# Mixture-of-experts loops on one core: VectorE's order of splits and results, and SyncE's order of loads

## The chip, the cores and the metric

The kernel runs on one NeuronCore of a Trainium2 chip (trn2). The metric is the device time of one execution in microseconds (us). The kernel before takes 2752.91 us, the median of three runs (2750.89 to 2754.65). The engines are named as in the profile: PE (TensorE, with PEld for its weight loads), DVE (VectorE), ACT (ScalarE), POOL (GpSimd) and SP (SyncE, which here only issues DMAs). A name with q behind it (SPq, DVEq, POOLq) is the sequencer of that engine.

## The reference, cut to what matters

Eight images of 1024 tokens are embedded, get a class token, and pass an attention layer and a transformer layer whose feed-forward part is a mixture of 64 experts with two experts for each token. The change touches only the experts, which compute this (E is 64 experts, C is 512 slots of each, H is 128, F is 512):

```python
buf = jnp.zeros((E, C, H), x2.dtype).at[ef, posc].add(tok)
h = jax.nn.gelu(jnp.einsum('ech,ehf->ecf', buf, w1) + b1[:, None, :])
y = jnp.einsum('ecf,efh->ech', h, w2) + b2[:, None, :]
ys = y[ef, posc] * (gf * keep)[:, None]
moe_out = ys.reshape(T, TOPK, H).sum(axis=1).reshape(B, S, H)
return x + moe_out
```

## The kernel before, in words

Attention and routing come first and end near 2180 us of the span; POOL has by then scattered each token's row, with four routing columns behind its 128 values, into the slots of its two experts in device memory (`slots_in`, line 1347). Then the expert loops run over 64 experts, two to an iteration, one for each of two sets of buffers (`i` is 0 or 1). Each engine has its own program, written out by hand, and waits on semaphores; an engine runs its own instructions strictly in the order of its program.

- **SP** (lines 420 to 436) loads, in one iteration, the slots (line 426, tile N) and up weights (429, tile nT) of experts 2g and 2g+1, and then the down weights (434, tile ctxT) and the output bias (436, tile x2w) of both. A load waits until the expert two before it has freed the buffer: the slots when PE has transposed them (`tp`) and DVE has copied the routing columns (`mc`), the up weights when DVE has split them (`ws`), the down weights when PE has used them (`yp`) and DVE has taken the result (`yo`).
- **PE** has four steps, in the order of lines 707 to 719. `turn_slots` (684) transposes the 512 rows into psX, once the slots have landed and DVE has emptied psX of the expert before. `up` (692 to 694) makes the hidden layer in four banks of ps, with three matmuls for each bank, since rows and weights are each split into a high and a low part; it waits for DVE's splits (`xt`, `ws`) and, bank by bank, for ACT. `down` (702) makes 32 matmuls into a bank of its own for each i, after ACT's last activation, the down weights' landing and the older result in that bank.
- **ACT** (874 to 881) applies gelu to the four banks of each expert; a table load stands at the first activation of each iteration.
- **DVE** has two steps. `take_slots` (1193 to 1204) copies the routing columns (1196), splits the rows out of psX (1198, 1200) and splits the up weights (1202, 1204). `take_down` (1206 to 1223) waits for the down-projection, makes indices and gates out of the routing columns (1213 to 1215, 1219, 1220), adds the bias to the result (1216) and multiplies by the gates (1222).
- **POOL** (1398 to 1419) sends each expert's result to `shares` with four indirect DMAs (1403). `sent` waits for these to land and then counts up `ysf`, which `take_down` of two experts later waits for; as POOL's program has it, `sent` of an expert stands behind the sends of the next one.

The order of DVE in an iteration, and of PE, is this:

```python
take_slots(2 * g, g, 0)          # DVE, lines 1229 to 1232
take_down(2 * g - 1, g - 1, 1)
take_slots(2 * g + 1, g, 1)
take_down(2 * g, g, 0)

turn_slots(2 * g, g, 0)          # PE, lines 713 to 718
down(2 * g - 1, g - 1, 1)
turn_slots(2 * g + 1, g, 1)
up(2 * g, g, 0)
up(2 * g + 1, g, 1)
down(2 * g, g, 0)
```

After the loops SP loads both shares of each image, DVE adds them to the residual, and SP stores the output.

Of the kernel before, what the change touches and what calls it, by code (L numbers as in the profile page):

```python
# [7 lines left out]
ALU = mybir.AluOpType  # L8
# [8 lines left out]
P = 128  # L17
D = 128
# [7 lines left out]
E = 64  # L26
# [100 lines left out]
def build(nc, x, cls_tok, pe, tokW, wq1, wk1, wv1, bq1, bk1, bv1, wo1, bo1,  # L127
# [3 lines left out]
    with ctx:  # L131
# [6 lines left out]
        def sem(name):  # L138
# [139 lines left out]
            wa0 wa1 wb0 wb1 bb0 bb1 xi0 xi1 tp xt xh wh ws hp gl yp yo yst0 yst1 done  # L278
            tick mc mk blank kept yl0 yl1 yl2 yl3 yl4 yl5 yl6 yl7 both whole out ysf""".split()
        s = {n: sem("s_" + n) for n in names}  # L280
# [41 lines left out]
        def _(sp):  # L322
# [96 lines left out]
            sp.wait_ge(s["scat"], 16 * B * NT * TOPK)  # L419
            with sp.Fori(0, E // 2) as g:  # L420

                for i in range(2):
                    e = 2 * g + i
                    sp.wait_ge(s["tp"], e + 1)
                    sp.wait_ge(s["mc"], e + 1)
                    sp.dma_start(xflat[i], slots_in[bass.ds(e * CAP, CAP), :].rearrange("(p c) d -> p (c d)", p=P)
                                 ).then_inc(s["xi%d" % i], 16)
                    sp.wait_ge(s["ws"], e + 1)
                    sp.dma_start(w1t[i], w1[bass.ds(e * D, D), :]).then_inc(s["wa%d" % i], 16)
                for i in range(2):  # L430
                    e = 2 * g + i
                    sp.wait_ge(s["yp"], e + 1)
                    sp.wait_ge(s["yo"], e + 1)
                    sp.dma_start(w2t[i], w2[bass.ds(e * P, P), :].rearrange("p (f d) -> p f d", d=D)).then_inc(
                        s["wb%d" % i], 16)
                    sp.dma_start(b2t[i], b2[bass.ds(e, 1), :].broadcast_to([P, D])).then_inc(s["bb%d" % i], 16)

            for i in range(2):
# [446 lines left out]
        def _(dve):  # L885
# [307 lines left out]
            def take_slots(e, g, i):  # L1193

                dve.wait_ge(s["tp"], e + 3)
                dve.tensor_copy(meta[:, i, :, :], xin[i][:, :, D:ROW]).then_inc(s["mc"], 1)
                dve.wait_ge(s["hp"], FC * (e + 1))
                dve.tensor_copy(xh[i], psX[:, :]).then_inc(s["xh"], 1)  # L1198
                dve.wait_ge(s["xh"], e + 1)
                dve.tensor_tensor(xl[i], psX[:, :], xh[i].bitcast(F32), ALU.subtract).then_inc(s["xt"], 1)  # L1200
                dve.wait_ge(s["wa%d" % i], 16 * g + 16)
                dve.tensor_copy(w1h[i], w1t[i]).then_inc(s["wh"], 1)  # L1202
                dve.wait_ge(s["wh"], e + 1)
                dve.tensor_tensor(w1l[i], w1t[i], w1h[i].bitcast(F32), ALU.subtract).then_inc(s["ws"], 1)  # L1204

            def take_down(e, g, i):
                dve.wait_ge(s["yp"], e + 3)
                dve.wait_ge(s["bb%d" % i], 16 * g + 16)
                dve.wait_ge(s["ysf"], e + 1)
                dve.wait_ge(s["mc"], e + 3)  # L1210
                row, g0, g1, first = (meta[:, i, :, j] for j in range(4))
                this = iota1[:, bass.ds(e, 1)]
                dve.tensor_scalar(part[:, 0, :], first, this, float(TOT), ALU.not_equal, ALU.mult)  # L1213
                dve.scalar_tensor_tensor(part[:, 1, :], first, this, g0, ALU.is_equal, ALU.mult)  # L1214
                dve.scalar_tensor_tensor(part[:, 2, :], first, this, g1, ALU.not_equal, ALU.mult)
                dve.tensor_tensor(yout[i], ps[:, 4 + i, :].rearrange("p (c d) -> p c d", d=D),  # L1216
                                  b2t[i].unsqueeze(1).broadcast_to([P, SC, D]), ALU.add).then_inc(s["mk"], 1)
                dve.wait_ge(s["mk"], 2 * e + 1)
                dve.scalar_tensor_tensor(oidx[:, i, :], row, OUT_OF_BOUNDS, part[:, 0, :], ALU.add, ALU.add)
                dve.tensor_tensor(og[:, i, :], part[:, 1, :], part[:, 2, :], ALU.add).then_inc(s["mk"], 1)  # L1220
                dve.wait_ge(s["mk"], 2 * e + 2)
                dve.tensor_tensor(yout[i], yout[i], og[:, i, :].unsqueeze(2).broadcast_to([P, SC, D]),  # L1222
                                  ALU.mult).then_inc(s["yo"], 1)

            take_slots(0, 0, 0)
            take_slots(1, 0, 1)
            take_down(0, 0, 0)
            with dve.Fori(1, E // 2) as g:
                take_slots(2 * g, g, 0)
                take_down(2 * g - 1, g - 1, 1)  # L1230
                take_slots(2 * g + 1, g, 1)
                take_down(2 * g, g, 0)
            take_down(E - 1, E // 2 - 1, 1)

# [10 lines left out]
        def _(pool):  # L1245
# [4 lines left out]
            pool.sem_inc(s["x2f"], 1)  # L1250
            pool.sem_inc(s["ysf"], 2)
            last_slot = pool.to_reg(SLOTS - 1)
# [154 lines left out]

            def sent(g, i):
                pool.wait_ge(s["yst%d" % i], 16 * SC * g + 16 * SC)
                pool.sem_inc(s["ysf"], 1)  # L1410

            pool.wait_ge(s["blank"], 16 * TOPK * TOT // CAP)
            send(0, 0)
            with pool.Fori(0, E // 2 - 1) as g:
                send(2 * g + 1, 1)
                sent(g, 0)
                send(2 * g + 2, 0)
                sent(g, 1)
            send(E - 1, 1)

# [62 lines left out]
```

## Time and profile before

| what | us |
|---|---|
| median of the three runs | 2752.91 |
| the profiled execution, its own time | 2761.72 |
| its span | 2759.9 |
| ahead of the first even down-projection | 2193.28 |
| from there to the last even down-projection | 509.87 |
| behind it | 56.75 |

The profile shows one execution. A row of the timeline has the start in us from the span's start, the duration, the engine, the line, the operation, the tile written and the tiles read, with shapes and count; in brackets stands how long the engine was idle before it and what ended that. A matmul's duration reaches past the start of the next one, since they are pipelined. A row of the waits has the waiting engine and line, whom it waited for, the total, the number of times and the longest. The landing of a DMA is the time from its issue until its data have arrived, as minimum, median and maximum over the issues of a line.

### The profile page before, as it was taken

What the parts mean: (1) busy time and instruction counts of PE and PEld (TensorE: products, weight loads), DVE (VectorE), ACT (ScalarE), POOL (GpSimd) and SP (SyncE); (2) the same over time, 40 slices, a digit from 0 to 9 for tenths busy, and PEclk for the clock granted to TensorE, in tenths of its full rate; (3) what the DMA queues carried; (4) which work ended last, traced back from release to release, by engine and by line L of the source; (5) the groups of instructions that cost most, each with busy time, mean ns of one, the idle gap of its engine ahead of it and who ended that gap; (6) DMA issues with size and microseconds to landing.
All of it is one profiled execution on the core that took longest, in us unless ns stands there. A gap on an engine that the chain in (4) does not pass through costs nothing. (4 is left out here: it accounts for less than half of the span.)

```text
span 2759.9 us, 60144 instructions
## 1 busy us (share of the span) xinstructions
PE 2346.5 (85%) x17992; PEld 1267.1 (46%) x17992; DVE 1970.8 (71%) x4809; ACT 1627.7 (59%) x3289; POOL 831.0 (30%) x1230
## 2 busy tenths in 40 slices
PE   3879999898899999899999989899995398888982
PEld 2333333343333344343434434333342388888882
DVE  1768788888878788887878787887872255555555
ACT  1357777666677777666777767677772143334330
POOL 2032110324310122514011252401024455555552
PEclk9989999999999999998999999899995699999996
DMA  1354202122211212121212212120202233334335
GB/s 37 69 150 119 48 19 52 35 51 46 42 37 26 48 24 50 31 49 30 52 28 37 48 38 48 19 37 13 48 2 57 61 115 107 110 109 127 119 107 211
DMA packets 116565, 169.44 MB, mean 61 GB/s; under 512 B 32231, under 2 KB 68203, under 8 KB 116288
## 3 DMA queue, kind: packets, MB, share of 16 engines
q1 hardware_dynamic: 95488, 130.37, 20.8%
q0 software_dynamic: 20800, 35.68, 3.9%
q8 instruction: 138, 2.26, 0.3%
q14 instruction: 139, 1.14, 0.1%
HBM read 70.61 MB, written 60.99 MB: 48 GB/s over the span
## 5 line engine op out<-in xcount | busy, mean ns | idle before, releaser
L908 DVE TENSOR_REDUCE mxu<-ps 128x1 f32<-128x512 f32 x2048 | 1335.4, 683 | 340.5 <-PE ps L473 329.4
L836 ACT ACTIVATE pr<-ps 128x512 f32<-128x512 f32 x2048 | 1114.6, 594 | 398.3 <-PE ps L490 375.8
L473 PE MATMUL ps<-kst,qst 64*128 64x512 f32 x2048 | 818.3, 475 | 33.8 <-DVE mxu L908 11.5
L490 PE MATMUL ps<-qst,kst 64*128 64x512 f32 x2048 | 824.0, 472 | 15.3 <-ACT pr L836 15.3
L500 PE MATMUL psV<-pr,vt 128*32 128x256 f32 x8192 | 684.5, 407 | 6.2 <-ACT avs L745 4.1
L473 PEld LDWEIGHTS ps<-kst,qst 64*128 64x128 f32 x2048 | 336.7, 194 | 383.8 <-DVE mxu L908 276.5
L490 PEld LDWEIGHTS ps<-qst,kst 64*128 64x128 f32 x2048 | 336.0, 192 | 37.8 <-ACT pr L836 35.2
L500 PEld LDWEIGHTS psV<-pr,vt 128*32 128x32 f32 x8192 | 165.9, 110 | 370.2 <-issue 246.0
L1318 POOL TENSOR_TENSOR Ut<-vcb,pck 128x128 f32<-128x128 f32 x128 | 51.6, 410 | 853.6 <-ACT pck L729 839.3
L1403 POOL DMA_INDIRECT shares<-hb,oidx x256 | 268.2, 1048 | 82.8 <-issue 74.6
L702 PE MATMUL ps<-ctxT,pr 128*128 128x128 f32 x2048 | 239.0, 275 | 0.0
L702 PEld LDWEIGHTS ps<-ctxT,pr 128*128 128x128 f32 x2048 | 236.3, 192 | 1.6
L880 ACT ACT_TABLE_LOAD x32 | 41.1, 1283 | 312.0 <-PE ps L694 312.0
L880 ACT ACTIVATE pr<-ps,b1t 128x512 f32<-128x512 f32 x256 | 165.8, 688 | 37.6 <-PE ps L694 35.5
L1213 DVE TENSOR_SCALAR part<-meta,iota 128x4 f32<-128x4 f32 x64 | 14.5, 227 | 239.3 <-PE ps L702 230.8
L692 PE MATMUL ps<-kh,qh 128*128 128x512 f32 x256 | 118.1, 462 | 58.9 <-DVE ql L1204 56.4
L1347 POOL DMA_INDIRECT slots_in<-x2w,sidx x144 | 141.0, 979 | 45.7 <-issue 45.7
L692 PEld LDWEIGHTS ps<-kh,qh 128*128 128x128 f32 x256 | 79.6, 311 | 76.7 <-ACT pr L880 48.2
L693 PE MATMUL ps<-kh,ql 128*128 128x512 f32 x256 | 104.0, 406 | 0.0
L694 PE MATMUL ps<-kl,qh 128*128 128x512 f32 x256 | 103.6, 405 | 0.0
L1267 POOL TENSOR_TENSOR sm<-st 128x9 f32<-128x9 f32 x32 | 6.8, 214 | 316.6 <-DVE st L945 315.3
L1325 POOL TENSOR_TENSOR ohs<-oh 128x576 bf16<-128x576 f32 x8 | 11.3, 1417 | 238.8 <-DVE oh L1061 238.8
(231 smaller groups left out, 2678.5 us busy)
## 6 DMA issues: line engine op xcount, KB each, us to landing
slots_in<-zero POOLq DMA_DIRECT2D x64, 264.0 KB, 4.8
N<-slots_in SPq DMA_DIRECT2D x64, 264.0 KB, 3.6
qst<-qh SPq DMA_DIRECT2D x256, 64.0 KB
kst<-kh SPq DMA_DIRECT2D x256, 64.0 KB
nT<-in_w SPq DMA_DIRECT2D x64, 256.0 KB, 3.9
ctxT<-in_w SPq DMA_DIRECT2D x64, 256.0 KB, 2.6
shares<-zero POOLq DMA_DIRECT2D x36, 256.0 KB, 2.5
qst<-ql SPq DMA_DIRECT2D x128, 64.0 KB
```

The costliest lines, as they stand in the source:

```text
L473: pe_.matmul(ps[:, 3 + u % 3, :], qst[half, h // 2, c * P:(c + 1) * P], kst[half, h // 2, 512 * i:512 * i + 512], start=True, stop=True).t ...
L490: pe_.matmul(ps[:, u % 3, :], kst[half, h // 2, c * P:(c + 1) * P], qst[half, h // 2, 512 * i:512 * i + 512], start=True, stop=True).then_ ...
L500: mm = pe_.matmul(psV[32 * j:32 * j + 32, 0:256], vt[:, w, c, h, :], pr[:, t % 4, 256 * j:256 * j + 256], start=(c == 0), stop=(c == NC - 1))
L692: pe_.matmul(ps[:, f, :], w1h[i][:, f:F:FC], xh[i], start=True, stop=False)
L693: pe_.matmul(ps[:, f, :], w1l[i][:, f:F:FC], xh[i], start=False, stop=False)
L694: pe_.matmul(ps[:, f, :], w1h[i][:, f:F:FC], xl[i], start=False, stop=True).then_inc(s["hp"], 1)
L702: mm = pe_.matmul(ps[:, 4 + i, c * P:(c + 1) * P], hid[i][:, f, c * P:(c + 1) * P], w2t[i][:, f, :], start=(f == 0), stop=(f == FC - 1))
L836: act.activation(pr[:, t % 4, 512 * i:512 * i + 512], ps[:, (2 * t + i) % 3, :], ACT.Exp, scale=SCALE).then_inc(s["exp"], 1)
L880: act.activation(hid[i][:, f, :], ps[:, f, :], ACT.Gelu_apprx_tanh, bias=b1t[:, f, bass.ds(e, 1)]).then_inc(s["gl"], 1)
L908: dve.tensor_reduce(mxu[:, w, h, c, i:i + 1], ps[:, 3 + u % 3, :], AX_X, ALU.max).then_inc(s["p1u"], 1)
L1347: pool.indirect_dma_start(out=slots_in, out_offset=bass.IndirectOffsetOnAxis(ap=sidx[:, c, k:k + 1], axis=0), in_=x2w[:, c, :], in_offset= ...
L1403: pool.indirect_dma_start(out=shares, out_offset=bass.IndirectOffsetOnAxis(ap=oidx[:, i, c:c + 1], axis=0), in_=yout[i][:, c, :], in_offse ...
```

## The change

DVE's iteration becomes, for each i in turn, `take_slots` of expert 2g+i, `take_down` of expert 2g-2+i, and `keep_meta` of 2g+i, which is the copy of the routing columns, taken out of `take_slots`. In `take_down` the indices and gates are made first, ahead of the waits for the down-projection and the bias, and the wait on POOL's `ysf` is replaced by a wait for the landing of the older sends themselves (`yst`). POOL's `sent` and the semaphore `ysf` are gone. SP loads, in an iteration, the slots and the up weights of expert 2g+2, the down weights and bias of expert 2g, and then the same for 2g+3 and 2g+1; the first two experts' slots and up weights are loaded ahead of the loop and the last two experts' down weights behind it. The programs of PE and ACT stay.

```diff
--- before.py
+++ after.py
@@ -417,24 +417,33 @@
 
             sp.wait_ge(s["attended"], 1)
             sp.wait_ge(s["scat"], 16 * B * NT * TOPK)
-            with sp.Fori(0, E // 2) as g:
-
+            def load_up(e, i):
+                sp.wait_ge(s["ws"], e + 1)
+                sp.dma_start(w1t[i], w1[bass.ds(e * D, D), :]).then_inc(s["wa%d" % i], 16)
+
+            def load_slots(e, i):
+                sp.wait_ge(s["tp"], e + 1)
+                sp.wait_ge(s["mc"], e + 1)
+                sp.dma_start(xflat[i], slots_in[bass.ds(e * CAP, CAP), :].rearrange("(p c) d -> p (c d)", p=P)
+                             ).then_inc(s["xi%d" % i], 16)
+
+            def load_down(e, i):
+                sp.wait_ge(s["yp"], e + 1)
+                sp.wait_ge(s["yo"], e + 1)
+                sp.dma_start(w2t[i], w2[bass.ds(e * P, P), :].rearrange("p (f d) -> p f d", d=D)).then_inc(
+                    s["wb%d" % i], 16)
+                sp.dma_start(b2t[i], b2[bass.ds(e, 1), :].broadcast_to([P, D])).then_inc(s["bb%d" % i], 16)
+
+            for i in range(2):
+                load_slots(i, i)
+                load_up(i, i)
+            with sp.Fori(0, E // 2 - 1) as g:
                 for i in range(2):
-                    e = 2 * g + i
-                    sp.wait_ge(s["tp"], e + 1)
-                    sp.wait_ge(s["mc"], e + 1)
-                    sp.dma_start(xflat[i], slots_in[bass.ds(e * CAP, CAP), :].rearrange("(p c) d -> p (c d)", p=P)
-                                 ).then_inc(s["xi%d" % i], 16)
-                    sp.wait_ge(s["ws"], e + 1)
-                    sp.dma_start(w1t[i], w1[bass.ds(e * D, D), :]).then_inc(s["wa%d" % i], 16)
-                for i in range(2):
-                    e = 2 * g + i
-                    sp.wait_ge(s["yp"], e + 1)
-                    sp.wait_ge(s["yo"], e + 1)
-                    sp.dma_start(w2t[i], w2[bass.ds(e * P, P), :].rearrange("p (f d) -> p f d", d=D)).then_inc(
-                        s["wb%d" % i], 16)
-                    sp.dma_start(b2t[i], b2[bass.ds(e, 1), :].broadcast_to([P, D])).then_inc(s["bb%d" % i], 16)
-
+                    load_slots(2 * g + (2 + i), i)
+                    load_up(2 * g + (2 + i), i)
+                    load_down(2 * g + i, i)
+            for i in range(2):
+                load_down(E - 2 + i, i)
             for i in range(2):
                 sp.wait_ge(s["yst%d" % i], 16 * SC * (E // 2))
             for b in range(B):
@@ -1193,7 +1202,6 @@
             def take_slots(e, g, i):
 
                 dve.wait_ge(s["tp"], e + 3)
-                dve.tensor_copy(meta[:, i, :, :], xin[i][:, :, D:ROW]).then_inc(s["mc"], 1)
                 dve.wait_ge(s["hp"], FC * (e + 1))
                 dve.tensor_copy(xh[i], psX[:, :]).then_inc(s["xh"], 1)
                 dve.wait_ge(s["xh"], e + 1)
@@ -1203,34 +1211,47 @@
                 dve.wait_ge(s["wh"], e + 1)
                 dve.tensor_tensor(w1l[i], w1t[i], w1h[i].bitcast(F32), ALU.subtract).then_inc(s["ws"], 1)
 
+            def keep_meta(e, i):
+
+                dve.tensor_copy(meta[:, i, :, :], xin[i][:, :, D:ROW]).then_inc(s["mc"], 1)
+
             def take_down(e, g, i):
-                dve.wait_ge(s["yp"], e + 3)
-                dve.wait_ge(s["bb%d" % i], 16 * g + 16)
-                dve.wait_ge(s["ysf"], e + 1)
+
                 dve.wait_ge(s["mc"], e + 3)
+                if later(g):
+                    dve.wait_ge(s["yst%d" % i], 16 * SC * g)
                 row, g0, g1, first = (meta[:, i, :, j] for j in range(4))
                 this = iota1[:, bass.ds(e, 1)]
                 dve.tensor_scalar(part[:, 0, :], first, this, float(TOT), ALU.not_equal, ALU.mult)
                 dve.scalar_tensor_tensor(part[:, 1, :], first, this, g0, ALU.is_equal, ALU.mult)
-                dve.scalar_tensor_tensor(part[:, 2, :], first, this, g1, ALU.not_equal, ALU.mult)
+                dve.scalar_tensor_tensor(part[:, 2, :], first, this, g1, ALU.not_equal, ALU.mult
+                                         ).then_inc(s["mk"], 1)
+                dve.wait_ge(s["mk"], 2 * e + 1)
+                dve.scalar_tensor_tensor(oidx[:, i, :], row, OUT_OF_BOUNDS, part[:, 0, :], ALU.add, ALU.add)
+                dve.tensor_tensor(og[:, i, :], part[:, 1, :], part[:, 2, :], ALU.add)
+                dve.wait_ge(s["yp"], e + 3)
+                dve.wait_ge(s["bb%d" % i], 16 * g + 16)
                 dve.tensor_tensor(yout[i], ps[:, 4 + i, :].rearrange("p (c d) -> p c d", d=D),
                                   b2t[i].unsqueeze(1).broadcast_to([P, SC, D]), ALU.add).then_inc(s["mk"], 1)
-                dve.wait_ge(s["mk"], 2 * e + 1)
-                dve.scalar_tensor_tensor(oidx[:, i, :], row, OUT_OF_BOUNDS, part[:, 0, :], ALU.add, ALU.add)
-                dve.tensor_tensor(og[:, i, :], part[:, 1, :], part[:, 2, :], ALU.add).then_inc(s["mk"], 1)
                 dve.wait_ge(s["mk"], 2 * e + 2)
                 dve.tensor_tensor(yout[i], yout[i], og[:, i, :].unsqueeze(2).broadcast_to([P, SC, D]),
                                   ALU.mult).then_inc(s["yo"], 1)
 
-            take_slots(0, 0, 0)
-            take_slots(1, 0, 1)
-            take_down(0, 0, 0)
-            with dve.Fori(1, E // 2) as g:
-                take_slots(2 * g, g, 0)
-                take_down(2 * g - 1, g - 1, 1)
-                take_slots(2 * g + 1, g, 1)
-                take_down(2 * g, g, 0)
-            take_down(E - 1, E // 2 - 1, 1)
+            for i in range(2):
+                take_slots(i, 0, i)
+                keep_meta(i, i)
+
+            def pair(g):
+                for i in range(2):
+                    take_slots(2 * g + i, g, i)
+                    take_down(2 * g + (i - 2), g - 1, i)
+                    keep_meta(2 * g + i, i)
+
+            pair(1)
+            with dve.Fori(2, E // 2) as g:
+                pair(g)
+            for i in range(2):
+                take_down(E - 2 + i, E // 2 - 1, i)
 
             dve.wait_ge(s["kept"], 16 * (B - 2))
             dve.wait_ge(s["res"], B)
@@ -1248,7 +1269,6 @@
             pool.memset(tick[:, :], 0.0).then_inc(s["tick"], 1)
             pool.wait_ge(s["tick"], 1)
             pool.sem_inc(s["x2f"], 1)
-            pool.sem_inc(s["ysf"], 2)
             last_slot = pool.to_reg(SLOTS - 1)
             last_share = pool.to_reg(TOPK * TOT - 1)
             pool.sem_inc(s["tok"], 1)
@@ -1405,18 +1425,10 @@
                         in_=yout[i][:, c, :], in_offset=None, bounds_check=last_share,
                         oob_is_err=False).then_inc(s["yst%d" % i], 16)
 
-            def sent(g, i):
-                pool.wait_ge(s["yst%d" % i], 16 * SC * g + 16 * SC)
-                pool.sem_inc(s["ysf"], 1)
-
             pool.wait_ge(s["blank"], 16 * TOPK * TOT // CAP)
-            send(0, 0)
-            with pool.Fori(0, E // 2 - 1) as g:
-                send(2 * g + 1, 1)
-                sent(g, 0)
-                send(2 * g + 2, 0)
-                sent(g, 1)
-            send(E - 1, 1)
+            with pool.Fori(0, E // 2) as g:
+                for i in range(2):
+                    send(2 * g + i, i)
 
 
 def position_encoding():
```

The name `ysf` also leaves the list of semaphores.

## Rows read from the trace of the kernel before

**Rows 1.** the page's first line

```profile
span 2759.9 us, 60144 instructions
```

**Rows 2.** stages: us, PE, PEld, DVE, ACT, POOL busy, PEclk, DMA, GB/s

```profile
2193.28:2703.15 509.87, 450.98 (x2977) 431.22 (x2976) 272.99 (x744) 200.24 (x280) 277.92 (x309) 0.99 0.38 111
```

**Rows 3.** timeline of PE, first and last even down-projection (start, us)

```profile
2193.28 3.73 PE L702 MATMUL ps<-ctxT,pr 128*128 128x128 f32 x32
...
2703.15 7.31 PE L702 MATMUL ps<-ctxT,pr 128*128 128x128 f32 x64
```

**Rows 4.** timeline of PE, one ordinary period

```profile
2440.14 3.73 PE L702 MATMUL ps<-ctxT,pr 128*128 128x128 f32 x32
2443.71 0.60 PE L684 MATMUL psX<-ident,N 128*128 128x128 f32 x4
2444.15 3.74 PE L702 MATMUL ps<-ctxT,pr 128*128 128x128 f32 x32
2447.72 0.60 PE L684 MATMUL psX<-ident,N 128*128 128x128 f32 x4
2448.70 0.62 PE L692 MATMUL ps<-kh,qh 128*128 128x512 f32 x1 [0.38 <-DVE ql L1204]
...
2453.24 0.63 PE L692 MATMUL ps<-kh,qh 128*128 128x512 f32 x1 [1.33 <-DVE ql L1204]
...
2456.29 3.73 PE L702 MATMUL ps<-ctxT,pr 128*128 128x128 f32 x32
```

**Rows 5.** waits of the expert loops; us in total, times, longest us

```profile
PE ps L692 <- DVE ql L1204: 56.4, 60, 3.9
...
DVE part L1213 <- POOLq L1410: 8.5, 4, 2.5
```

**Rows 6.** timeline of DVE, the same period

```profile
2444.02 0.23 DVE L1213 TENSOR_SCALAR part<-meta,iota 128x4 f32<-128x4 f32 x1 [8.29 <-PE ps L702]
...
2446.11 0.68 DVE L1198 CAST kh<-psX 128x512 fp32r<-128x512 f32 x1
...
2448.49 0.22 DVE L1213 TENSOR_SCALAR part<-meta,iota 128x4 f32<-128x4 f32 x1
...
2449.61 0.16 DVE L1219 SCALAR_TENSOR_TENSOR oidx<-meta,part 128x4 uint32<-128x4 f32 x1
2449.69 0.22 DVE L1220 TENSOR_TENSOR og<-part 128x4 f32<-128x4 f32 x1
2449.95 0.69 DVE L1222 TENSOR_TENSOR hb<-hb,og 128x512 f32<-128x512 f32 x1
...
2452.41 0.69 DVE L1204 TENSOR_TENSOR ql<-nT,qh 128x512 fp32r<-128x512 f32 x1
```

**Rows 7.** timeline of ACT, the same period

```profile
2449.90 1.28 ACT L880 ACT_TABLE_LOAD   x1 [8.77 <-PE ps L694]
2451.20 2.42 ACT L880 ACTIVATE pr<-ps,b1t 128x512 f32<-128x512 f32 x4
```

**Rows 8.** the page's costliest groups; busy us, mean ns, idle before

```profile
L1403 POOL DMA_INDIRECT shares<-hb,oidx x256 | 268.2, 1048 | 82.8 <-issue 74.6
...
L880 ACT ACTIVATE pr<-ps,b1t 128x512 f32<-128x512 f32 x256 | 165.8, 688 | 37.6 <-PE ps L694 35.5
```

**Rows 9.** landing of POOL's sends (line 1403), expert loops

```profile
DMA to landing us min/median/max: 2.1/2.4/4.4
```

**Rows 10.** timeline of SP's issues, the same period

```profile
2452.21 0.33 SPq L426 DMA_DIRECT2D N<-slots_in  x1
2452.73 0.33 SPq L429 DMA_DIRECT2D nT<-in_w  x1
2453.39 0.33 SPq L426 DMA_DIRECT2D N<-slots_in  x1
```

**Rows 11.** landing of the down weights (line 434), expert loops

```profile
DMA to landing us min/median/max: 2.5/2.6/2.7
```

**Rows 12.** landing of the up weights (line 429), expert loops

```profile
DMA to landing us min/median/max: 3.4/3.9/4.9
```

More of the change, by code:

```diff
@@ L278, in build @@
             wa0 wa1 wb0 wb1 bb0 bb1 xi0 xi1 tp xt xh wh ws hp gl yp yo yst0 yst1 done
-            tick mc mk blank kept yl0 yl1 yl2 yl3 yl4 yl5 yl6 yl7 both whole out ysf""".split()
+            tick mc mk blank kept yl0 yl1 yl2 yl3 yl4 yl5 yl6 yl7 both whole out""".split()
         s = {n: sem("s_" + n) for n in names}
```

## The prediction, made before the changed kernel was run

> **What bounds it now.** I read the page for the span and the table of stages for the share that the change can touch. The span is 2759.9 us [rows 1]. The change touches only the expert loops. From the first down-projection of expert 0 to that of expert 62 they last 509.87 us, at a granted clock of 0.99, with PE busy for 450.98 of them and DVE for 272.99 [rows 2]. So PE is nearly, but not quite, full there, and DVE is far from it on average: what DVE costs is a matter of order, not of its sum.
>
> Next, the timeline of PE gives the rhythm. Down-projections of even experts start at 2193.28 and, for the last, at 2703.15 [rows 3]: 31 periods, 16.45 us on average. An ordinary period is 2440.14 to 2456.29, which is 16.15 [rows 4]. So 509.87 - 31 x 16.15 = 9.2 us belong to a few longer ones.
>
> Within an ordinary period (call the experts of this pair 2g and 2g+1, the next 2g+2 and 2g+3) PE runs down(2g), the transposes of 2g+2, down(2g+1), the transposes of 2g+3, up(2g+2), up(2g+3). It stands still twice, 0.38 us ahead of up(2g+2) and 1.33 ahead of up(2g+3), both times for DVE's L1204, the last part of the weight split [rows 4]. Over the stage these waits are 56.4 us, the longest 3.9 [rows 5]. DVE's timeline says why the split is late: although the transposes of 2g+2 end at 2443.71 + 0.60 = 2444.31 [rows 4], DVE begins the result of expert 2g at 2444.02 and takes the rows of 2g+2 only at 2446.11 [rows 6]. From there everything is back to back: rows and weights of 2g+2, result of 2g+1 from 2448.49, rows and weights of 2g+3 until 2452.41 + 0.69 = 2453.10, and up(2g+3) starts at 2453.24. **The bound is this chain:** down(2g), result of 2g, split, result of 2g+1, split, up(2g+3), and round again.
>
> **The order on DVE.** The change puts the split of 2g+2 ahead of the result, and the result is now that of 2g, not of 2g+1, before the split of 2g+3. Number and kind of heavy instructions between L1198 of 2g+2 and up(2g+3) stay: split, result, split. That stretch was 2453.24 - 2446.11 = 7.13 us [rows 4, 6]. Its start moves from 2446.11 to the end of the transposes plus a handover. For that I take 0.10: PE to DVE was 2443.87 (2440.14 + 3.73) to 2444.02, or 0.15, and DVE to PE 2453.10 to 2453.24, or 0.14, both including a wait that ends; 0 and 0.15 are the ends. So it starts at 2444.41, 1.70 earlier. Nothing else holds it: down(2g) was over before those transposes, the rows and weights were loaded a period ahead.
>
> Inside the result, the index instructions move ahead of the wait for PE, and one wait of DVE on its own result moves from L1220/L1222 to L1215/L1219. A step with such a wait takes 0.26 (2449.69 to 2449.95), one without 0.08 (2449.61 to 2449.69) [rows 6]. Two such waits stood there and two stand there now, so I take zero; the ends are -0.2 and +0.2 a result.
>
> The copy of the four routing columns goes from the head of the rows' step to the end of the result's; one still lies in the stretch.
>
> up(2g+3) thus starts at 2444.41 + 7.13 = 2451.54, not 2453.24, and the period becomes 16.15 - 1.70 = 14.45. **31 x 1.70 = 52.7 us.**
>
> **Is PE ready that early?** It leaves the second transposes at 2447.72 + 0.44 (the step from 2443.71 to 2444.15) = 2448.16 [rows 4]. DVE's first split was over by 2448.56 (up(2g+2)'s 2448.70 less the handover), so it will be by 2444.41 + (2448.56 - 2446.11) = 2446.86, and up(2g+2) no longer waits (the 0.38 goes). Up takes 3.05 (2453.24 to 2456.29) if started cold, so PE is free by 2451.2 at the latest and waits some 0.3 to 0.6 for DVE. ACT must have emptied the first bank: its table load began 1.20 after up(2g+2) (2448.70 to 2449.90) and the first activation 1.30 later [rows 7]. One activation takes 0.688 [rows 8], so the bank is free at 2448.16 + 1.20 + 1.30 + 0.69 = 2451.35, 0.2 ahead of DVE. So DVE stays the bound, with PE and ACT close behind.
>
> **The waits for POOL.** DVE's result waited for a count that POOL gives in its own order, behind the next expert's sends: 8.5 us in 4 waits [rows 5]. Afterwards DVE waits for the landing itself, of sends two experts older. A send is 4 x (1.048 + 82.8/256) = 5.5 us [rows 8] and lands after 2.4, 4.4 at most [rows 9]. The sends of 2g follow its result, ready near 2448.9, and are down by 2448.9 + 0.7 + 5.5 + 4.4 = 2459.5; the result of 2g+2 starts 2.38 behind its split's start (2446.11 to 2448.49), at 2444.41 + 2.38 + 14.45 = 2461.2. POOL needs 11 of 14.45 us. So the 9.2 us of long periods go in the profiled execution. Whether the timed runs have them I can't see; ends 0 and 9.2, and I take half, 4.6.
>
> **SP's order.** Every load moves: the down weights of 2g+2 now stand behind slots and up weights of 2g+4, and that slots load waits for the routing copy. All have their buffer free then: a result takes 2449.95 + 0.69 - 2448.49 = 2.15 [rows 6], so the copy ends at about 2444.41 + 2.38 + 2.15 + 0.1 = 2449.0, slots go out at 2449.2, up weights 0.52 and down weights 1.18 later (2452.21, 2452.73, 2453.39) [rows 10], so at 2450.4. Down(2g+2) needs them at 2451.54 + 3.05 = 2454.59: 4.2 us. Alone such a load lands in 2.6 [rows 11]; in the burst of four a weight load takes 3.9, at most 4.9 [rows 12]. Third in a burst is nearest to the latter row: I take 3.9, hidden by 0.3, with 2.6 and 4.9 as ends. For 2g+3 all is some 4.5 us later on both sides, with a 0.57 wait of PE as further cover. The Trainium skill (DMA: Bandwidth & Descriptors, section Anatomy of one DMA) fits a transfer on GpSimd's queue as about 2.0 us plus its bytes over 436 GB/s. By that, an estimate, 256 KB alone takes 2.6, and three loads of 776 KB in all would be down 3.8 after the first issue, the last one still 2.6 after its own. The lone load agrees; the bursts, at 3.9, don't, so the measurement decides, and by the page the sum would stay the same with more margin.
>
> Prologue: the down weights of expert 0 now wait for the first split, but two up-projections of 3.05 us stand between the two, which covers a landing of 4.9. Tail: the last pair's index work is done early, so of the 2.15 of a result only the two heavy instructions, about 1.4, follow the matmuls: 0.7 us.
>
> **Sum:** 52.7 + 4.6 + 0.7 = 58.0. The profiled execution took 2761.72 (span 2759.9), the median of the runs is 2752.91, 8.8 less; I subtract from the median: **2694.9 us**. Within 0.2% is about what a measurement here can tell from no change.
>
> **Rivals.**
> 1. The down weights come late in most periods, at the 4.9 of [rows 12]: 0.7 past need, 31 x 0.7 = 22, so 2717 us. For it: three loads and the sends share the DMA engines in a shorter period. Against: one load fewer ahead than in the old burst's last.
> 2. DVE's result turns out 0.2 cheaper and ACT's first bank sets the pace: period 14.25, another 6 us, and all 9.2 go: 2684 us. For it: the index work is off the waits. Against: nothing heavy is removed.
> 3. **Slower:** the down weights land only after the older expert's sends. Those end at 2448.9 + 0.7 + 5.5 + 2.4 = 2457.5, 2.9 past need: period 17.35, 31 x 1.20 = 37 more, less 5.3: 2785 us. It decides once the weights land over 4.2 + 1.7 = 5.9 us after their issue. Against: no weight load took more than 4.9 with sends running beside it.
> 4. The order gains nothing, since the transposes of 2g+2 must wait for slots loaded only after the routing copy: 2753 or, without POOL's waits, 2748. Against: they land by 2449.2 + 4.9 = 2454.1, and those transposes come after 2454.59 + 3.57 (2440.14 to 2443.71) = 2458.2.
>
> **Numbers.** Forecast 0.76, rival 1 0.14, rival 2 0.05, rival 3 0.03, rival 4 0.02. Range: the forecast's own ends are 9.2 or 0 of the stalls (4.6 either way) and 0.2 a period (6): 2684 to 2706; with rival 2 that is 0.81 of the chance, but these ends are themselves estimates, so I widen to 2682 and, into rival 1, to 2715. Faster 0.95, same 0.02, slower 0.03.
>
> **What would show it.** Right: periods of 14.4 us; L1198 starting some 0.1 us after the transposes; up(2g+2) without a wait and up(2g+3) waiting up to 0.6 for L1204; no DVE wait on POOL; down-projections not waiting for DMA. Wrong: a wait of L702 for a load of its weights (rivals 1, 3), a PE wait for L880 (rival 2), transposes waiting for slots (rival 4), or a wait of DVE for a landing of sends.

## The result, and the profile after

The changed kernel takes 2688.97 us (median of four runs, 2686.51 to 2692.89), the kernel before 2751.90 beside it. The ratio is 0.9774, with a 95% interval from 0.9756 to 0.9792: 62 us faster, 57 to 67 by the interval. The forecast was 2694.9 us, 58 us faster.

The stages of the changed kernel, split as in [rows 2] at the first and the last down-projection of an even expert (us, then the busy times of PE, PEld, DVE, ACT and POOL, the granted clock, the DMA share and GB/s):

```profile
0.00:2182.02 2182.02, 1870.18 (x14952) 822.40 (x14953) 1670.09 (x4035) 1425.00 (x3009) 542.78 (x910) 0.95 0.21 45
2182.02:2630.74 448.72, 442.94 (x2978) 428.84 (x2977) 272.61 (x744) 191.24 (x280) 256.98 (x305) 1.00 0.41 126
2630.74:2687.10 56.36, 7.30 (x65) 7.11 (x63) 25.93 (x30) 0.96 (x2) 12.74 (x16) 0.61 0.70 251
```

The expert loops take 448.72 us instead of 509.87, which is 61.15 less, with the same work: PE runs 2978 matmuls for 2977 and is busy for 442.94 us (450.98 before), DVE for 272.61 (272.99). The granted clock is 1.00, against 0.99. The stretch ahead of the loops is 11.3 us shorter too, but nothing was changed there: that stretch starts the loops anywhere from 2179 to 2193 us in the traces of this study, and is the main reason why one execution differs from the next by some us. In the profiled execution of before it was a long one.

One period on PE, as in [rows 4] (down-projection L711, transposes L693, up-projection L701 to L703; the matmuls between are left out):

```profile
2399.14 3.73 PE L711 MATMUL ps<-ctxT,pr 128*128 128x128 f32 x32
2402.71 0.60 PE L693 MATMUL psX<-ident,N 128*128 128x128 f32 x4
2403.15 3.74 PE L711 MATMUL ps<-ctxT,pr 128*128 128x128 f32 x32
2406.72 0.60 PE L693 MATMUL psX<-ident,N 128*128 128x128 f32 x4
2407.08 0.60 PE L701 MATMUL ps<-kh,qh 128*128 128x512 f32 x1
...
2410.51 0.63 PE L701 MATMUL ps<-kh,qh 128*128 128x512 f32 x1 [0.24 <-DVE ql L1212]
...
2413.86 3.81 PE L711 MATMUL ps<-ctxT,pr 128*128 128x128 f32 x32
```

The reader is to see two things. Up(2g+2) at 2407.08 follows the second transposes without a wait, where it waited 0.38 before. Up(2g+3) at 2410.51 still waits for the split, but 0.24 instead of 1.33. This period has 14.72 us, 0.3 more than the usual 14.42, since its last down-projection starts that much later than usual after the matmuls ahead of it. The same period on DVE, as in [rows 6] (split L1206 to L1212, index work from L1225, bias L1234, gates L1237, routing copy L1216):

```profile
2403.44 0.69 DVE L1206 CAST kh<-psX 128x512 fp32r<-128x512 f32 x1 [5.39 <-PE psX L693]
...
2405.84 0.22 DVE L1225 TENSOR_SCALAR part<-meta,iota 128x4 f32<-128x4 f32 x1
...
2406.51 0.69 DVE L1234 TENSOR_TENSOR hb<-ps,x2w 128x512 f32<-128x512 f32 x1
2407.23 0.69 DVE L1237 TENSOR_TENSOR hb<-hb,og 128x512 f32<-128x512 f32 x1
2407.84 0.17 DVE L1216 COPY meta<-N 128x16 f32<-128x16 f32 x1
2407.91 0.68 DVE L1206 CAST kh<-psX 128x512 fp32r<-128x512 f32 x1
...
2409.69 0.69 DVE L1212 TENSOR_TENSOR ql<-nT,qh 128x512 fp32r<-128x512 f32 x1
```

The split of 2g+2 starts at 2403.44, 0.13 after the end of the transposes (2402.71 + 0.60); DVE had been idle 5.39 us until then. The older result (2405.84 to 2407.84) lies between the two splits, with PE's part long done. From L1206 to up(2g+3) it is 7.07 us, 7.13 before.

The waits over the loops, as in [rows 5] (total, times, longest):

```profile
PEld ps L701 <- ACT pr L889: 14.6, 31, 0.6
PE ps L701 <- DVE ql L1212: 4.1, 17, 0.3
PEld ps L711 <- DMA ctxT<-in_w: 2.7, 9, 0.5
...
PE ps L711 <- DMA ctxT<-in_w: 0.4, 2, 0.2
```

PE's 56.4 us of waiting for the split have become 4.1. ACT's first bank is the other thing that up(2g+3) waits for. Counted over the 31 periods of this trace, up(2g+3) starts 0.13 after DVE's last split in 25; in the other six it starts 0.05 after ACT's first activation and 0.16 to 0.33 after the split. In those six the down-projection of the odd expert ahead was late by 0.15 to 0.32, and with it up(2g+2) and ACT. The weights of down-projections are the third thing: PE's weight loads wait 2.7 us in all for them. SP issues them here, for the even and then the odd expert, at

```profile
2395.02 0.33 SPq L433 DMA_DIRECT2D ctxT<-in_w  x1
...
2399.40 0.33 SPq L433 DMA_DIRECT2D ctxT<-in_w  x1
```

which is 4.12 us ahead of their use at 2399.14, and 3.75 ahead of that at 2403.15.

The loads now come in bursts of three, and the small one of the bias, instead of four. In the list of DMA issues (out, in, queue, KB each, median us from issue to landing) the up weights, second of the three, are

```profile
nT<-in_w SPq DMA_DIRECT2D x64, 256.0 KB, 2.8
```

where a load of the old burst took 3.9 [rows 12]. The down weights are now the third. This trace gives no landing for them; the second trace of the same kernel (line 433) does:

```profile
DMA to landing us min/median/max: 2.6/3.8/4.3
```

Before, those of one expert went out by themselves, with the bias, and took 2.6 [rows 11], so what the up weights gain the down weights lose. The Trainium skill (DMA: Bandwidth & Descriptors, section Anatomy of one DMA) gives, for a transfer on GpSimd's queue, about 2.0 us plus the bytes over 436 GB/s, which is, as an estimate, 2.6 for 256 KB. On SP's queue the up weights come within 0.2 of that; the down weights, 1.2 more, do not.

### The profile page after: what moved, and what is told of

Read it like the earlier page. It is cut to its first block and busy times, and to the rows that moved or that the text cites. A ratio compares the mean times of both kernels' runs of the same rounds, so it can differ in the third digit from the quotient of the medians.

```text
span 2687.1 us, 60087 instructions
## 1 busy us (share of the span) xinstructions
PE 2320.4 (86%) x17992; PEld 1258.4 (47%) x17992; DVE 1968.6 (73%) x4809; ACT 1617.2 (60%) x3289; POOL 812.5 (30%) x1230
## 5 line engine op out<-in xcount | busy, mean ns | idle before, releaser
L1423 POOL DMA_INDIRECT shares<-hb,oidx x256 | 256.8, 1003 | 82.6 <-issue 82.6
L711 PE MATMUL ps<-ctxT,pr 128*128 128x128 f32 x2048 | 240.7, 276 | 0.8 <-DMA ctxT<-in_w 0.4
L711 PEld LDWEIGHTS ps<-ctxT,pr 128*128 128x128 f32 x2048 | 235.5, 192 | 5.4 <-DMA ctxT<-in_w 2.7
L1206 DVE CAST kh<-psX 128x512 fp32r<-128x512 f32 x64 | 44.0, 687 | 200.1 <-PE psX L693 200.0
L889 ACT ACTIVATE pr<-ps,b1t 128x512 f32<-128x512 f32 x256 | 156.8, 693 | 1.0
L701 PE MATMUL ps<-kh,qh 128*128 128x512 f32 x256 | 116.2, 454 | 5.0 <-DVE ql L1212 4.1
L703 PE MATMUL ps<-kl,qh 128*128 128x512 f32 x256 | 102.4, 400 | 0.0
L701 PEld LDWEIGHTS ps<-kh,qh 128*128 128x128 f32 x256 | 79.6, 311 | 15.2 <-ACT pr L889 14.6
L1345 POOL TENSOR_TENSOR ohs<-oh 128x576 bf16<-128x576 f32 x8 | 11.3, 1412 | 237.9 <-DVE oh L1070 237.9
```

The lines of the kernel that those rows point to most:

```text
L701: pe_.matmul(ps[:, f, :], w1h[i][:, f:F:FC], xh[i], start=True, stop=False)
L703: pe_.matmul(ps[:, f, :], w1h[i][:, f:F:FC], xl[i], start=False, stop=True).then_inc(s["hp"], 1)
L711: mm = pe_.matmul(ps[:, 4 + i, c * P:(c + 1) * P], hid[i][:, f, c * P:(c + 1) * P], w2t[i][:, f, :], start=(f == 0), stop=(f == FC - 1))
L889: act.activation(hid[i][:, f, :], ps[:, f, :], ACT.Gelu_apprx_tanh, bias=b1t[:, f, bass.ds(e, 1)]).then_inc(s["gl"], 1)
L1423: pool.indirect_dma_start(out=shares, out_offset=bass.IndirectOffsetOnAxis(ap=oidx[:, i, c:c + 1], axis=0), in_=yout[i][:, c, :], in_offse ...
```

## The experiments

All ratios are to the kernel before, timed beside them on the same chip. The loops are measured in each trace as above; that takes out the scatter of the stretch ahead of them. The usual period is the one that occurs most often. The edits are condensed: several statements can share a line, and the first and last experts, outside the loops, move along.

| kernel | ratio, 95% interval | expert loops, us | usual period, us |
|---|---|---|---|
| before | 1 | 509.87 | 16.13 |
| changed | 0.9774 (0.9756 to 0.9792) | 448.72 | 14.42 |
| changed, once more | 0.9771 (0.9751 to 0.9792) | 449.00 | 14.42 |
| POOL's part alone | 0.9994 (0.9984 to 1.0003) | 503.71 | 16.23 to 16.30 |
| VectorE's order undone | 0.9858 (0.9843 to 0.9873) | 471.75 | 15.22 |
| SyncE's order undone | 0.9841 (0.9828 to 0.9854) | 464.30 | 14.6 to 15.4 |
| POOL's part undone | 0.9819 (0.9798 to 0.9840) | 456.41 | 14.42 |
| index work undone | 0.9786 (0.9770 to 0.9803) | 449.13 | 14.42 |
| down weights first | 0.9767 (0.9750 to 0.9784) | 447.08 | 14.42 |
| table load early | 0.9771 (0.9753 to 0.9790) | 449.30 | 14.42 |
| splits first | 0.9765 (0.9748 to 0.9781) | 440.88 | 14.20 |
| splits first, table early | 0.9739 (0.9724 to 0.9755) | 433.75 | 13.97 |

**The changed kernel once more.** No edit.

> The changed kernel once more, as a yardstick beside the next three on the same chip: 0.977 of before (0.976 to 0.979), expert loops of about 449 us, periods of 14.4 us.

It came out as expected, 2692.11 us.

**VectorE's order undone.** In the changed kernel:

```diff
-    take_slots(2 * g + i, g, i); take_down(2 * g + (i - 2), g - 1, i); keep_meta(2 * g + i, i)
+    take_slots(2 * g, g, 0);     keep_meta(2 * g, 0);     take_down(2 * g - 1, g - 1, 1)
+    take_slots(2 * g + 1, g, 1); keep_meta(2 * g + 1, 1); take_down(2 * g, g, 0)
```

> The changed kernel with VectorE's old order of steps (result of 2g ahead of the split of 2g+2); index work still ahead of the wait for PE, SyncE and POOL as changed. Theory: the order of split and result carries most. With the index work out of the way only the bias and gate instructions stand between the down-projection and the next split, some 1.4 us instead of 2.1, so periods of about 15.4 us: 29 us slower than the changed kernel, ratio to before about 0.988. Rival A: the index work carries nothing, periods 16.1, 50 us slower than the changed kernel (0.996). Rival B: the order carries nothing, the time is that of the changed kernel (0.977).

The loops are 23.0 us longer than the changed kernel's, the periods 15.22; the theory's 15.4 was 0.2 too long. Its DVE timeline shows what is left between the down-projection, over at 2409.79 (2406.06 + 3.73 on PE), and the next split:

```profile
2404.05 0.23 DVE L1225 TENSOR_SCALAR part<-meta,iota 128x4 f32<-128x4 f32 x1 [1.08 <-DMA shares<-hb,oidx]
...
2409.83 0.69 DVE L1234 TENSOR_TENSOR hb<-ps,x2w 128x512 f32<-128x512 f32 x1 [5.02 <-PE ps L711]
2410.56 0.69 DVE L1237 TENSOR_TENSOR hb<-hb,og 128x512 f32<-128x512 f32 x1
2411.17 0.68 DVE L1206 CAST kh<-psX 128x512 fp32r<-128x512 f32 x1
```

The index work, from 2404.05, is done during the wait; the bias comes 0.04 after PE and the split 1.34 later. In the kernel before that stretch was 2443.87 to 2446.11 [rows 6], 2.24, so 0.86 of the 16.13 - 15.22 = 0.91 a period comes from here. So in the old order the index work, which the prediction put at zero, is worth some 0.9 a period together with the move of the routing copy, and the order of split and result the other 0.74 to 0.80. SP's order and POOL's part are those of the changed kernel here; DVE sets the pace in both, as up(2g+3) starts 0.13 after its split in all 31 periods of this trace and of that of before.

**Index work undone.** In the changed kernel, `take_down` has its old body, with all waits first and the bias ahead of `oidx` and `og`, so that the first `mk` wait stands behind the bias:

```diff
+    dve.wait_ge(s["yp"], e + 3); dve.wait_ge(s["bb%d" % i], 16 * g + 16)
     dve.wait_ge(s["mc"], e + 3)
...
+    dve.tensor_tensor(yout[i], ps[:, 4 + i, :]..., ALU.add).then_inc(s["mk"], 1)
     dve.wait_ge(s["mk"], 2 * e + 1)
...
-    dve.wait_ge(s["yp"], e + 3); dve.wait_ge(s["bb%d" % i], 16 * g + 16)
-    dve.tensor_tensor(yout[i], ps[:, 4 + i, :]..., ALU.add).then_inc(s["mk"], 1)
```

> The changed kernel with the index and gate instructions back behind the waits for PE, in their old places. Theory: in the new order the result stands between two splits and PE is long done, so their place is worth nothing in the loops (periods of 14.4 us, within 0.1), at most 0.7 us in the tail: the changed kernel's time within 3 us. Rival: the place matters in the new order too, as the prediction's ends of 0.2 us a period allowed: 6 us slower.

The loops are 449.13 us, 0.13 from the changed kernel's second trace. In the new order the place of the index work is worth nothing. The two parts of the change overlap: moving the index work ahead of the wait takes it off the path in the old order, and the new order takes it off by itself, since the whole result then lies beside PE's work. (The timed ratio is 4 us behind, with both intervals overlapping widely.)

**POOL's part alone**, in the kernel before:

```diff
-    dve.wait_ge(s["ysf"], e + 1)
+    if later(g): dve.wait_ge(s["yst%d" % i], 16 * SC * g)
...
-    sent(g, 0)
-    sent(g, 1)
```

> The kernel before with one part of the change: VectorE waits for the landing of the older sends itself, the count on POOL is gone; order of VectorE and of SyncE as before. Theory: the three long periods (9.2 us together in the profile of before) are in the timed runs too and go with the count, so about 9 us faster than before (ratio 0.9967), all periods 16.1 us, no wait of VectorE on POOL. Rival: timed runs have them only half or not at all, as the prediction took with 4.6 us: 0 to 5 us faster (0.998 to 1.000).

The theory fell by the clock: 1.6 us faster, from 4.4 faster to 0.8 slower, which is in the rival's range. The trace tells why the sum is so small. The long periods are gone, the longest is 16.30, but the usual ones are 0.10 to 0.17 longer, 503.71 - 31 x 16.13 = 3.7 us in all. The chain of waits shows the place; first of this kernel, from the end of a down-projection to the first index instruction (start, us, what; steps named "issue" left out between):

```profile
2452.17 0.03 issue
2452.20 0.04 DVEq L1210
...
2452.28 0.02 DVEq L1211
...
2452.35 0.05 DVEq L1214
...
2452.45 0.18 DVE part L1214
```

and the same stretch in the kernel before:

```profile
2443.89 0.03 issue
2443.92 0.05 DVEq L1213
...
2444.02 0.18 DVE part L1213
```

Three steps of DVE's sequencer (L1210, L1211, L1214) stand between PE's end and the work here, 0.28 us, where one stood before, 0.13. In the kernel before, the wait for PE is the last of the waits as they are built, and the others (L1209, L1210) are passed some 7.5 us earlier, at 2436.3 to 2436.4, while DVE is idle; here the wait for PE comes first and two steps follow it. Why the built programs differ in this is not shown. The prediction didn't have this cost; in the changed kernel it is off the path, since PE's signal is not what comes last there. As an estimate, with it taken off, about 5 us of the long periods were in the timed runs, between the theory's 9 and nothing; the interval allows 3 to 8. The stretch behind the loops is 1.3 us longer in this trace than in that of before; whether it is so in the timed runs is not known.

The long periods do not come by chance. The longest two in the trace of before, 19.94 and 20.96 us, begin with the down-projections of experts 28 and 56. In all twelve traces of this study exactly two of POOL's 256 sends start some 2.2 us late, always the same two, 112 sends apart: the second of the four sends of expert 28, and that of expert 56. In the kernel before DVE then waits for POOL's count:

```profile
2430.20 0.97 POOL L1403 DMA_INDIRECT shares<-hb,oidx  x1 [2.17 <-issue]
...
2431.17 0.23 DVE L1213 TENSOR_SCALAR part<-meta,iota 128x4 f32<-128x4 f32 x1 [2.53 <-POOLq L1410]
```

So the place in POOL's program decides, and the timed runs most likely have these two periods as well, though they have no trace.

**POOL's part undone**, in the changed kernel (the edit above, the other way round).

> The changed kernel with POOL's count and its place behind the next expert's sends put back. Theory: in the new order the result of 2g+2 starts some 4 us after that count, more than the 2.2 us by which POOL was once late, so nothing is lost: the changed kernel's time within 2 us (0.977 to 0.978). Rival: the count still delays VectorE in a few periods, 9 us (0.981).

The rival was right: the loops are 7.7 us longer (the ratio, 0.9819, is some 12 us behind that of the changed kernel), in three periods of 15.69, 18.59 and 16.80. Waits of this kernel over the loops:

```profile
PEld ps L711 <- DMA ctxT<-in_w: 9.3, 12, 2.7
PE ps L711 <- DMA ctxT<-in_w: 6.4, 5, 2.5
DVE part L1224 <- POOLq L1430: 6.2, 3, 2.5
```

DVE waits three times for the count, 6.2 us, and PE then waits for its down weights, since SP loads them only when that result is done. The longest such step in the timeline (send of POOL, first index instruction of DVE, down-projection of PE):

```profile
2395.68 0.98 POOL L1423 DMA_INDIRECT shares<-hb,oidx  x1 [2.17 <-issue]
...
2396.65 0.23 DVE L1224 TENSOR_SCALAR part<-meta,iota 128x4 f32<-128x4 f32 x1 [2.53 <-POOLq L1430]
...
2403.93 0.49 PE L711 MATMUL ps<-ctxT,pr 128*128 128x128 f32 x2 [2.46 <-DMA ctxT<-in_w]
```

POOL's send is 2.17 us late, DVE 2.53, PE 2.46. The 4 us of slack in the theory held for the experts 2g alone; the count for 2g+1 comes behind the send of 2g+2, which starts only 0.7 us after the result of 2g+2, and so just ahead of its use; in an ordinary period the count is given at 2379.2 and the index work starts at 2379.54. The two late sends are in the changed kernel's trace as well, at 2397.5 and 2600.3, and nobody waits for them there.

**SyncE's order undone**, in the changed kernel:

```diff
-    load_slots(2 * g + (2 + i), i); load_up(2 * g + (2 + i), i); load_down(2 * g + i, i)
+    for i in range(2): load_slots(2 * g + i, i); load_up(2 * g + i, i)
+    for i in range(2): load_down(2 * g + i, i)
```

> The changed kernel with SyncE's old order (slots and up weights of both experts, then down weights of both). Theory: the down weights of 2g+2 then stand behind the slots of 2g+5, which wait for the routing copy of 2g+3; they go out about 10.2 us after the first split's start and land 2.9 to 4 us later, 3 to 4 us after PE needs them: periods of 17.3 to 18.4 us, 1.01 to 1.02 of before, with waits of the down-projection for its weights. Rival: the loads have slack in any order, the time is that of the changed kernel (0.977).

Both were wrong. The loops are 15.6 us longer than the changed kernel's, not 90 to 120 and not 0, and it isn't the down weights that are late. Issues of SP in one period, and the transposes that need the slots loaded at 2408.16:

```profile
2402.27 0.33 SPq L434 DMA_DIRECT2D ctxT<-in_w  x1
...
2406.73 0.33 SPq L434 DMA_DIRECT2D ctxT<-in_w  x1
...
2408.16 0.33 SPq L426 DMA_DIRECT2D N<-slots_in  x1
...
2409.34 0.33 SPq L426 DMA_DIRECT2D N<-slots_in  x1
```

```profile
2412.03 0.65 PE L684 MATMUL psX<-ident,N 128*128 128x128 f32 x4 [0.52 <-DMA N<-slots_in]
```

Over the loops PE waits for slots 24 times, and for no down weights:

```profile
PE psX L684 <- DMA N<-slots_in: 10.4, 24, 1.1
```

The old order puts the down weights of both experts (L434, 2402.27 and 2406.73), each after a result, ahead of the slots of both (L426). So the slots go out 3.87 us ahead of the transposes as they ran, 3.35 ahead of where PE was ready for them, and land after 3.2 to 4.5 (median 3.8). I had taken the phase of SP's loop the wrong way round. What follows is that the new order of loads is a part of the gain: without it the slots would be the next thing to be late, by 0.5 us a period.

**Down weights first**, in the changed kernel:

```diff
-    load_slots(2 * g + (2 + i), i); load_up(2 * g + (2 + i), i); load_down(2 * g + i, i)
+    load_down(2 * g + i, i); load_slots(2 * g + (2 + i), i); load_up(2 * g + (2 + i), i)
```

> The changed kernel with the down weights issued ahead of the next pair's slots and up weights. Theory: the changed kernel's periods between 14.31 and 14.81 differ by how late the down weights land, as third load of a burst; issued first they are early and all periods are 14.31: 31 x (14.475 - 14.31) = 5 us faster than the changed kernel (0.9755 of before). Rival: the lateness has another source, no change.

All periods are now 14.41 to 14.44 but the first, 14.32, and no down-projection waits for a load. That is 1.6 to 1.9 us in the loops, not 5: the floor was 14.42, not 14.31. The first period is the one that stands outside DVE's loop, with waits on constants; there the split starts 0.04 after the transposes, in the loop 0.13. So the late down weights cost the changed kernel 1.6 to 1.9 us in the loops. By the clock the gain can't be told from none.

**Table load early**, in the changed kernel (one activation of a column that nobody reads):

```diff
 with act.Fori(0, E // 2) as g:
+    act.activation(clc[:, 0:1], zero[:, 0:1], ACT.Gelu_apprx_tanh)
```

> The changed kernel with one activation of a single column, of no use for the result, at the head of ScalarE's iteration, so that the table load stands there and not behind the first up-projection. Theory: VectorE still sets the start of the second up-projection, about 0.1 us behind ScalarE: 0 to 3 us faster than the changed kernel. Rival: ScalarE sets it, periods 0.3 shorter, 9 us.

No change, 449.30 us: alone, ACT is not the bound.

**Splits first**, in the changed kernel (the down weights are also loaded first, as soon as PE is done with the old ones, and the bias apart from them):

```diff
+    take_slots(2 * g, g, 0); gates(2 * g - 2, g - 1, 0); keep_meta(2 * g, 0)
+    take_slots(2 * g + 1, g, 1)
+    result(2 * g - 2, g - 1, 0)
+    gates(2 * g - 1, g - 1, 1); keep_meta(2 * g + 1, 1); result(2 * g - 1, g - 1, 1)
```

> The changed kernel with both splits of a pair ahead of both results on VectorE (index work and routing copy between the two splits), and the down weights loaded first, as soon as PE is done with the old ones. Theory: VectorE leaves the path, but the table load keeps ScalarE at 1.09 + 0.1 + 1.28 + 0.69 + 0.12 = 3.28 us behind the start of the first up-projection, 0.46 more than the up-projection's 2.82: periods of about 14.27 instead of 14.48, 6 us faster than the changed kernel (0.975 of before). Rival: with VectorE gone from the path the matmuls are the bound, periods of 13.6, 27 us faster (0.9675).

Periods of 14.20, 0.07 under the theory, and PE waits for ACT's first bank alone:

```profile
PEld ps L707 <- ACT pr L895: 10.0, 29, 0.4
```

The first matmul of up(2g+3) starts 0.05 after ACT's first activation in each period. The stretch behind the loops is 58.6 us, 2.3 longer than the changed kernel's, and by the clock (0.9765) this kernel can't be told from the changed one.

**Splits first, table early.** Both edits.

> The same with the table load at the head of ScalarE's iteration. Theory: now nothing but the matmuls is left: 3.57 + 0.44 + 3.57 + 0.36 + 2 x 2.82 = 13.6 us a period, 27 us faster than the changed kernel, 0.9675 of before. Rival: something else steps in (loads, POOL's sends, ScalarE's activations), periods stay at 14.2, 0.975.

The bound is now the matmuls, at 13.97 and not 13.6: I had counted an up-projection with 2.82 where it takes 3.0. Its PE has no gap:

```profile
2400.20 3.73 PE L717 MATMUL ps<-ctxT,pr 128*128 128x128 f32 x32
2403.77 0.60 PE L699 MATMUL psX<-ident,N 128*128 128x128 f32 x4
2404.21 3.74 PE L717 MATMUL ps<-ctxT,pr 128*128 128x128 f32 x32
2407.78 0.60 PE L699 MATMUL psX<-ident,N 128*128 128x128 f32 x4
2408.14 0.60 PE L707 MATMUL ps<-kh,qh 128*128 128x512 f32 x1
...
2411.17 0.58 PE L707 MATMUL ps<-kh,qh 128*128 128x512 f32 x1
...
2414.17 2.06 PE L717 MATMUL ps<-ctxT,pr 128*128 128x128 f32 x17
```

3.57 + 0.44 + 3.57 + 0.36 + 3.03 + 3.00 is 13.97. This kernel, 2681.03 us, is the fastest of the study. By the loops it is 15 us ahead of the changed kernel; 2.8 of that are lost behind the loops (59.2 us for 56.36). By the clock it is some 9 us ahead, and the interval of its ratio (0.9724 to 0.9755) just clears that of the changed kernel's first timing (0.9756 to 0.9792) and not that of the second (0.9751 to 0.9792). The ratio, 0.9739, lies next to the rival's 0.975; only the trace shows that nothing but the matmuls is left in the loops.

## Why the prediction was right, and where it missed

- **What bounds it.** Right. The chain was result, split, result, split, up-projection, and its start moved to the transposes.
- **The order on DVE, 52.7 us.** The sum held: periods of 14.42 where 14.45 were forecast. The handover, taken as 0.10 between 0 and 0.15, was 0.13, the stretch behind it 7.07 for 7.13 in the period shown. But the step credits the order with all of it and the index work with zero. The runs show that this holds only in the new order; in the old one the index work and the routing copy carry about half.
- **PE and ACT close behind.** Right, and closer than forecast: 0.24 of waiting for DVE in the period shown, where 0.3 to 0.6 was expected, with ACT's first activation over 0.14 ahead of DVE's split; in six of 31 periods ACT's bank came last. Rival 2 was not met, since DVE became only 0.06 cheaper; with DVE taken out of the path by the splits first, ACT became the bound at 14.20, 0.22 below, and with its table load early as well, PE at 13.97.
- **The waits for POOL.** In the profiled execution all of the long periods went, as forecast; with the usual 16.13 for the 16.15 of the sum they are 9.8 us, not 9.2. One of the four waits of [rows 5], 2.27 us at 2711.4, lies behind the loops, so three waits, 6.2 us, stand behind them. For the timed runs half was taken, 4.6, between two ends and without a reason for the middle; that the forecast came as near as 4 us owes something to luck here. By the part alone it was about 5, with a cost of 3.7 beside it that the old order lays open and the new one hides; by the part undone it is 7.7 in the loops of the trace. The prediction saw the slack of the new wait rightly, and missed that the old count would have had almost none in the new order.
- **SP's order.** For the even experts the step held: the forecast had 4.2 us from the issue of the down weights to their use and a landing of 3.9; the trace has 4.12, and the second trace a landing of 3.8. For the odd ones it did not. The prediction put issue and use both 4.5 later; the issue is 4.38 later, the use only 4.01. That leaves 3.75 us for a landing of 3.8, and 12 of the 31 odd down-projections start over 0.05 late, against 3 of the even ones. PE's wait for DVE covers a part, as the prediction said it would. What is left is 448.72 - 31 x 14.42 = 1.7 us in the loops. Rival 1 is there in a few periods, at a thirteenth of its price. That the old order of loads would have cost 15.6 us in the new rhythm was not seen; the text has the loads' move as a risk alone.
- **The tail, 0.7 us.** It was 0.39, 56.75 to 56.36, and 0.8 in the second trace (55.99). With the index work back in its old place it is 56.3, so the traces scatter by as much as the term, and it is not shown.
- **The sum.** 58.0 against 62, with an interval of 57 to 67. In the traces 61.15 + 0.39 = 61.5 stand against 52.7 + 9.2 + 0.7 = 62.6; by usual periods the loops are 31 x (16.13 - 14.42) = 53.0 from the order, 9.8 from POOL, less 1.7 for late loads. The term that was too small for the clock is then the halved 9.2 for POOL, as far as the interval can tell.
- **Rivals 3 and 4.** No down-projection waited over 0.5 us for a load, and no transposes waited for slots. Both fall.

How much of the long periods the timed executions of before have is not shown directly: the timed runs have no trace, and the interval is as wide as the term. That the late sends are the same two in every trace speaks for most of it, the clock of POOL's part alone for about half. What makes these two sends late was not tried.

## What to carry to other kernels

Where an engine with much idle time sets the pace, write down the order of its steps between one signal and the next use, and ask which of them nobody is waiting for yet; here one reordering of the same instructions was worth most of 61 us. Moving the loads along with it is part of the same change: a new rhythm makes the next load late, by 0.5 us a period here. Then take the next bound from the same timeline before trying it alone: the table load was worth nothing until DVE was out of the way, and 7 us in the loops of the trace after that.

## What the hardware showed that was not expected

- What stands in DVE's sequencer between a signal and the work adds up: 0.28 us pass from PE's end to the work with three steps between (POOL's part alone), 0.13 with one (the kernel before), and 0.04 where the working instruction waits for itself (the bias in the kernel with VectorE's order undone, in the loop). The order of waits in the program is thus worth a look where such a handover is on the path.
- Two of POOL's 256 indirect sends start some 2.2 us late, the same two in all twelve traces, 112 sends apart. Whether anyone notices depends on who waits for POOL's place in its program instead of for the data.
- The same instructions ahead of the loops take from 2179 to 2193 us in different executions, more than several of the edits tried here are worth; only the loops' own duration in the traces tells those apart.
